# Cross-attention of a decoder block: key projections over three PSUM banks, a running maximum kept in PSUM, denominators summed in two rounded parts, and GpSimd and exponentials working on pairs of key tiles

### Which function is being tuned?

```python
q = (hidden_states @ Wq).reshape(B, Sq, H, D)            # B 16, Sq 56, H 16, D 128
k = (encoder_hidden_states @ Wk).reshape(B, Skv, H, D)   # Skv 1500, 128 channels in
v = (encoder_hidden_states @ Wv).reshape(B, Skv, H, D)
q = rmsnorm(q, gq)
k = rmsnorm(k, gk)
scores = jnp.einsum('bqhd,bkhd->bhqk', q, k) * scale
attn = jax.nn.softmax(scores, axis=-1)
out = jnp.einsum('bhqk,bkhd->bqhd', attn, v)
return out.reshape(B, Sq, H * D) @ Wo
```

### Which lines change?

- The projection's PSUM space goes from two pairs of banks to three single banks, handed back chunk by chunk. ScalarE squares the first chunk before the exponentials of the step, and the second after them.
- The freed bank holds the running maximum; only the last of the 12 goes to SBUF.
- GpSimd subtracts the maximum from two key tiles at a time, ScalarE exponentiates two at a time, and the denominators are added two tiles at a time and folded once per half. The shifts of phase 15 move from VectorE (three of four) to GpSimd, and the adds of phase 16 from VectorE (every other one) to GpSimd.
- The denominators are split into two rounded parts (ScalarE, then GpSimd), and the closing matmul becomes two matmuls of such parts; in phase 16 it stays as it was. It moves from the step with t = 6 to t = 8 (6 in the last half).
- The low part of the transposed context is written over the raw context. The context for two sequences ahead is therefore loaded in six parts, each behind the score matmuls that read its space, and the first MLP weights load one phase later.

```diff
-DEN_LAG = EXP_LAG + 1
+DEN_LAG = EXP_LAG + 2
+FOLD_LAG = DEN_LAG + 1
+ADDS = KT // 2
 PV_LAG = EXP_LAG + 3
-TD = 6
+TD = 8
+TD_LAST = 6
...
+def splits_den(ph, j):
+
+    return j >= 0 and ph.b != B and j % KT == TD - 2 and closes(ph, j + 2)
...
-def vector_shifts(ph, y):
-
-    return ph.b is not None and (ph.b == B - 1 and y % 4 != 3 or ph.b == B)
-
-
-def vector_adds(ph, y):
-
-    return ph.b is not None and ph.b == B and (y % 2 == 1 or y + DEN_LAG < 3)
+def lagged_pair(ph, j, lag):
+
+    y = lagged(ph, j, lag)
+    return y if y is not None and y % 2 == 0 else None
+
+
+def adds_done(ph, y):
+
+    half, k = y // KT, y % KT // 2
+    return ph.at(2 * ADDS, ADDS * half + max(k, 1))
+
+
+def vector_shifts(ph):
+
+    return ph.b == B
...
-        k_ps = ctx.enter_context(nc.psum_tensor("xa_k_ps", [P, 2, 2, 512], F32))
+        k_ps = ctx.enter_context(nc.psum_tensor("xa_k_ps", [P, 3, 512], F32))
+        max_ps = ctx.enter_context(nc.psum_tensor("xa_max_ps", [P, 512], F32))
...
+            def load_part(ph, c):
+
+                sp.wait_ge(s_done, pos_s(ph, KT + 2 * c + 1) + 1)
+                to = ph.shift(2)
+                src = a.ctxT[to.b] if to.b is not None else a.ctxT[bass.ds(to.at(1, 0), 1)].rearrange("o c k -> (o c) k")
+                sp.dma_start(ctxT_in[:, to.parity(), 2 * c:2 * c + 2, :].rearrange("c t p -> c (t p)"),
+                             src[:, 2 * c * KP:(2 * c + 2) * KP]).then_inc(part_loaded[to.parity()][c], 16)
...
-                    sp.dma_start(late.w1[:, :, :], a.w1T.rearrange("(k p) f -> p k f", p=P)).then_inc(late.w1_loaded, 16)
                 if ph.b == B:
                     sp.wait_ge(s_done, pos_s(Phase(B - 1), STEPS - 1) + 1)
+                    sp.dma_start(late.w1[:, :, :], a.w1T.rearrange("(k p) f -> p k f", p=P)).then_inc(late.w1_loaded, 16)
...
-                    y = lagged(ph, j, SHIFT_LAG)
-                    if y is not None and not vector_shifts(ph, y):
+                    y = lagged_pair(ph, j, SHIFT_LAG)
+                    if y is not None and not vector_shifts(ph):
                         if y % KT == 0:
                             pool.wait_ge(gmax_ready, ph.at(2, y // KT + 1))
-                        if ph.b == B - 1:
-                            pool.wait_ge(shift_done, ph.at(STEPS, y))
-                        pool.tensor_tensor(score_slot(y), score_slot(y), gmax[:, (y // KT) % 2, :],
-                                           ALU.subtract).then_inc(shift_done, 1)
-                    y = lagged(ph, j, DEN_LAG)
-                    if y is not None and y % KT and not vector_adds(ph, y):
-                        add_den(pool, ph, y)
+                        pool.tensor_tensor(score_pair(y), score_pair(y), gmax_pair(y), ALU.subtract
+                                           ).then_inc(shift_done, 2)
+                    y = lagged_pair(ph, j, DEN_LAG)
+                    if y is not None and y % KT:
+                        wait(pool, exp_done, ph.at(STEPS, y + 2))
+                        if y % KT == 2:
+                            wait(pool, den_done, ph.at(2 * ADDS, ADDS * (y // KT)))
+                            so_far = probs_pair(y - 2)
+                        else:
+                            wait(pool, den_done, ph.at(2 * ADDS, ADDS * (y // KT) + y % KT // 2 - 1))
+                            so_far = den2[:, :, :]
+                        pool.tensor_tensor(den2[:, :, :], probs_pair(y), so_far, ALU.add).then_inc(den_done, 1)
+                    y = lagged_pair(ph, j, FOLD_LAG)
+                    if y is not None and y % KT == KT - 2:
+                        before = Phase(ph.b, ph.pair, ph.i) if h else ph.shift(-1)
+                        if before.b is None or 2 * before.b + 1 - h >= 2:
+                            wait(pool, s_done, pos_d(before, 1 - h) + 1)
+                        wait(pool, den_done, ph.at(2 * ADDS, ADDS * (y // KT + 1) - 1))
+                        pool.tensor_tensor(den[:, :], den2[:, 0, :], den2[:, 1, :], ALU.add).then_inc(den_done, 1)
+                    if splits_den(ph, j - 1):
+                        pool.wait_ge(den_hi_ready, ph.at(2, h - 1))
+                        pool.tensor_tensor(den_lo[:, :], den[:, :], den_hi[:, :].bitcast(F32), ALU.subtract
+                                           ).then_inc(den_lo_ready, 1)
...
-                        wait(act, k_done, ph.at(STEPS, STEPS + j + 1))
+                        wait(act, k_done, ph.at(2 * STEPS, 2 * STEPS + 2 * j + 1))
                         wait(act, summed, ph.at(STEPS, STEPS + j - 1))
-                        k_cols = k_ps[0:KP, j % 2, :, :].rearrange("p k n -> p (k n)")
-                        for g in range(vector_heads(ph), UH):
-                            head = UH * (j % 2) + g
-                            own = k_cols[:, g * XD:(g + 1) * XD]
-                            act.activation(own, own, ACT.Square,
-                                           accum_out=ss[:, j // 2, head:head + 1])
-                        act.activation(squares(ph, j), k_cols[:, 0:vector_heads(ph) * XD], ACT.Square
+                        act.activation(squares(ph, j)[:, 0:4 * XD], k_ps[0:KP, (2 * j) % 3, :], ACT.Square
                                        ).then_inc(squared, 1)
...
-                    y = lagged(ph, j, EXP_LAG)
+                    y = lagged_pair(ph, j, EXP_LAG)
                     if y is not None:
-                        wait(act, shift_done, ph.at(STEPS, y + 1))
-                        wait(act, pv_done, ph.at(STEPS, y - NPR + 1))
-                        wait(act, den_done, ph.at(STEPS, y - NPR + 1))
-                        act.activation(probs[0:KP, y % NPR, :], score_slot(y), ACT.Exp).then_inc(exp_done, 1)
+                        wait(act, shift_done, ph.at(STEPS, y + 2))
+                        wait(act, pv_done, ph.at(STEPS, y - NPR + 2))
+                        if ph.b is None or STEPS * ph.b + y >= NPR:
+                            wait(act, den_done, adds_done(ph, y - NPR))
+                        act.activation(probs_pair(y), score_pair(y), ACT.Exp).then_inc(exp_done, 2)
+                    if ph.within(-1, 14):
+                        own = vector_heads(ph) - 4
+                        act.wait_ge(k_done, ph.at(2 * STEPS, 2 * STEPS + 2 * j + 2))
+                        for g in range(own, 4):
+                            head = UH * (j % 2) + 4 + g
+                            cols = k_ps[0:KP, (2 * j + 1) % 3, g * XD:(g + 1) * XD]
+                            act.activation(cols, cols, ACT.Square, accum_out=ss[:, j // 2, head:head + 1])
+                        act.activation(squares(ph, j)[:, 4 * XD:(4 + own) * XD],
+                                       k_ps[0:KP, (2 * j + 1) % 3, 0:own * XD], ACT.Square).then_inc(squared, 1)
+                    if splits_den(ph, j):
+                        act.wait_ge(den_done, ph.at(2 * ADDS, ADDS * (h - 1)))
+                        act.activation(den_hi[:, :], den[:, :], ACT.Copy).then_inc(den_hi_ready, 1)
...
-                        if t == 1:
-                            wait(dve, max_turned, ph.at(2, h - 1))
-                            dve.tensor_tensor(cmax[0:KP, h, :], score_slot(j), score_slot(j - 1), ALU.max
-                                              ).then_inc(max_done, 1)
-                        else:
-                            wait(dve, max_done, ph.at(2 * (KT - 1), (KT - 1) * h + t - 1))
-                            dve.tensor_tensor(cmax[0:KP, h, :], score_slot(j), cmax[0:KP, h, :], ALU.max
-                                              ).then_inc(max_done, 1)
+                        wait(dve, max_done, ph.at(2 * (KT - 1), (KT - 1) * h + t - 1))
+                        so_far = score_slot(j - 1) if t == 1 else max_ps[0:KP, 0:UW]
+                        if t == KT - 1:
+                            wait(dve, max_turned, ph.at(2, h))
+                        dve.tensor_tensor(cmax[0:KP, :] if t == KT - 1 else max_ps[0:KP, 0:UW], score_slot(j),
+                                          so_far, ALU.max).then_inc(max_done, 1)
...
-                return three(k_ps[0:KP, j % 2, c, :], ctxT_hi[:, i, t, :], ctxT_lo[:, i, t, :],
+                return three(k_ps[0:KP, (2 * j + c) % 3, :], ctxT_hi[:, i, t, :], ctxT_lo[:, i, t, :],
...
-                        wait(pe, squared, ph.at(STEPS, STEPS + j - 1))
-                        project_k(ph, j, 0)
+                        wait(pe, squared, ph.at(2 * STEPS, 2 * STEPS + 2 * j - 2))
+                        project_k(ph, j, 0).then_inc(k_done, 1)
...
-                        pe.wait_ge(den_done, ph.at(STEPS, KT * (h - 1)))
+                        out = s_ps[:, bank_d(ph, h), 0:UW]
                         wait(pe, s_taken, pos_d(ph, h) - 1)
-                        pe.matmul(s_ps[:, bank_d(ph, h), 0:UW], ones[:, 0:1].broadcast_to([KP, P]), den[:, h, :],
-                                  start=True, stop=True).then_inc(s_done, 1)
+                        if ph.b == B:
```

(86 more changed lines are left out.)

### Where does the old version spend its time?

The page is one execution under the profiler, slowest core; times in us unless marked ns, Lnnn a source line. Parts: engine busy times, 40 slices in busy tenths (PEclk is TensorE's granted clock), DMA queues, the critical chain, the costliest instruction groups (busy, mean ns, idle before and its releaser), DMA issues. The chain is left out here.

```text
span 1399.5 us, 23607 instructions
## 1 busy us (share of the span) xinstructions
PE 1354.1 (97%) x6366; PEld 1023.8 (73%) x6366; DVE 1220.2 (87%) x1785; ACT 911.7 (65%) x2726; POOL 1104.4 (79%) x991
## 2 busy tenths in 40 slices
PE   7799799999999999999999999999999999999978
PEld 4678678777777777777777777777777777767658
DVE  5779789999998899988998999999889999997675
ACT  2645477777777777777777777777777777742342
POOL 3700013999999999999999999999999999985140
PEclk9899999999999999999999999999999999999989
DMA  7040010001010100000010101010101000020200
GB/s 240 32 161 1 25 45 9 14 12 34 9 37 14 33 17 28 21 25 23 21 27 18 28 16 30 16 31 14 33 12 36 9 22 1 23 91 1 62 1 27
DMA packets 17922, 45.52 MB, mean 33 GB/s; under 512 B 1600, under 2 KB 11968, under 8 KB 17040
## 3 DMA queue, kind: packets, MB, share of 16 engines
q1 hardware_dynamic: 17088, 44.24, 9.7%
q10 hardware_dynamic: 720, 0.10, 0.0%
HBM read 40.41 MB, written 3.93 MB: 32 GB/s over the span
## 5 line engine op out<-in xcount | busy, mean ns | idle before, releaser
L977 POOL TENSOR_TENSOR xa_scores<-xa_scores,xa_gmax 125x448 f32<-125x448 f32 x352 | 455.3, 1297 | 13.9 <-DVE xa_scores L1116 13.9
L1147 PE MATMUL xa_k_ps<-wk_parts,xa_ctxT_hi 128*125 128x512 f32 x768 | 436.9, 569 | 4.9 <-DVE wk_parts L1140 4.9
L888 POOL TENSOR_TENSOR xa_den<-probs,xa_den 125x448 f32<-125x448 f32 x311 | 414.2, 1332 | 26.1 <-ACT probs L1037 12.6
L1214 PE MATMUL xa_o_ps<-probs,xa_ctx_nat 125*128 125x448 f32 x768 | 351.9, 539 | 0.0
L1101 DVE TENSOR_TENSOR xa_cmax<-xa_scores,xa_cmax 125x448 f32<-125x448 f32 x320 | 340.3, 1063 | 0.7
L1090 DVE TENSOR_REDUCE xa_ss<-xa_sq 125x6 f32<-125x768 f32 x360 | 338.1, 939 | 0.0
L1016 ACT ACTIVATE xa_k_ps<-xa_k_ps 125x128 f32<-125x128 f32 x720 | 190.1, 264 | 189.7 <-PE xa_k_ps L1149 140.6
L1149 PE MATMUL xa_k_ps<-wk_parts,xa_ctxT_lo 128*125 128x512 f32 x768 | 304.2, 396 | 0.0
L1148 PE MATMUL xa_k_ps<-wk_parts,xa_ctxT_hi 128*125 128x512 f32 x768 | 303.9, 396 | 0.0
L1018 ACT ACTIVATE xa_sq<-xa_k_ps 125x768 f32<-125x768 f32 x360 | 288.0, 800 | 0.0
L1075 DVE TENSOR_TENSOR xa_scores<-xa_s_ps,xa_rk 125x448 f32<-125x448 f32 x384 | 236.5, 616 | 56.7 <-PE xa_s_ps L1149 47.1
(11 more groups left out here) (163 smaller groups left out, 1653.8 us busy)
## 6 DMA issues: line engine op xcount, KB each, us to landing
ctxT_in<-in_ctxT SPq DMA_DIRECT2D x16, 750.0 KB, 10.8
xa_ctx_nat<-in_ctx SPq DMA_DIRECT2D x16, 750.0 KB
qo<-in_xq_w SPq DMA_DIRECT2D x1, 2048.0 KB, 11.1
qo<-in_xo_w SPq DMA_DIRECT2D x1, 2048.0 KB, 20.7
vo_scratch<-qo SPq DMA_DIRECT2D x2, 1024.0 KB, 4.2
vo<-vo_scratch SPq DMA_DIRECT2D x1, 2048.0 KB, 8.1
xq_wkT<-in_xk_wT SPq DMA_DIRECT2D x4, 256.0 KB, 4.1
probs<-in_xk_w SPq DMA_DIRECT2D x1, 1024.0 KB, 8.8
```

Source lines behind the costliest of these rows:

```text
L888: eng.tensor_tensor(den[:, hy, :], probs[0:KP, y % NPR, :], den[:, hy, :], ALU.add).then_inc(den_done, 1)
L977: pool.tensor_tensor(score_slot(y), score_slot(y), gmax[:, (y // KT) % 2, :], ALU.subtract).then_inc(shift_done, 1)
L1147: pe.matmul(out, l_hi, r_hi, start=True, stop=False)
L1214: pe.matmul(o_ps[:, hy, 0:UW], ctx_nat[:, of.parity(), ty, :], probs[0:KP, y % NPR, :], start=(ty == 0), stop=(ty == KT - 1)).then_inc(pv_ ...
```

### How fast was the old version?

| what | value |
| --- | --- |
| time, median of 3 runs | 1399.74 us (1399.17 to 1405.49) |
| the profiled execution's own time | 1401.35 us |
| its span | 1399.5 us |
| TensorE matmul busy | 1354.1 us (97%) |
| VectorE busy | 1220.2 us (87%) |
| GpSimd busy | 1104.4 us (79%) |
| ScalarE busy | 911.7 us (65%) |
| mean granted TensorE clock | 0.986 |
| ScalarE busy from 230 to 296 us | 49.96 us of 66 |

### What was predicted before the run?

The prediction took TensorE to bound phases 1 to 14; 0.35 us saved in each of 30 closings, 10.5 us, gave 1399.7 - 10.5 = 1389.2 us. It predicted 1389.5 us, range 1383 to 1396 us.

### What happened to the run time?

The kernel needs nearly the same time, 0.39% less.

The changed kernel takes 1397.55 us (median of 11 runs, 1395.02 to 1399.31) where the kernel before takes 1401.73 us (11 runs, 1399.17 to 1405.49). The ratio on record is 0.9961 with a 95% interval of 0.9942 to 0.998; that of the two medians is 0.9970. So it is faster, by 4.2 us (0.3%) by the medians; the forecast was 10.5 us.

The account below looks back on a forecast made before the run.

Parts of the forecast that it names:

- the two rounded parts are ready a step ahead: At the closing matmuls: both rounded parts of the denominators were claimed ready a step ahead; no time was given for it.
- The gain itself: Closings in phases 1 to 15, two halves each: 0.75 us becomes 0.40 us, gaining 0.35 us 30 times, 10.5 us.
- That TensorE bounds the steady phases: Phases 1 to 14: TensorE's matmuls follow without a gap, waiting 0.4 us in all for ScalarE's projection banks.
- work taken off VectorE and GpSimd is worth nothing there: Phases 1 to 14: work moved or shortened on VectorE, GpSimd and ScalarE is off the path that sets the end.
- The strongest counter-case: ScalarE hands a chunk back late, 0.05 us in 360 steps: 18 us, 1407 us; 0.08 for slower by over 0.5%.
- a microsecond or two: The start and the last two phases were allowed to move this much either way.
- That GpSimd keeps up in phase 15 because TensorE's output products hold that phase: Phase 15: GpSimd, at 1297 ns a shift, keeps up with the returned shifts, as TensorE's early output products hold the phase.

### Why was the prediction wrong?

**The main cause.** The closing matmul of each half was split into two matmuls of rounded parts, a high one made by ScalarE and a low one made by GpSimd. The forecast was 1389.5 us, 10.5 us less than before, with a range up to 1396 us; the change brought 1397.55 us, 4.2 us less by the medians. It fell short because TensorE had to wait for the low part of the denominators, which stood in GpSimd's queue behind a pair add of 2.1 us. With the low part taken ahead of that add, and nothing else altered, the kernel took 1389.53 us instead of 1397.55 us. The wait fell in six closings of thirty: the five first halves behind the loop's back-edge (177.30 us together, 173.12 us with the order mended) and the one in the first half of phase 15 (33.40 us against 29.71 us). The first five cost 4.2 us together. The last cost 3.7 us for a wait of 1.81 us: in the 4 us behind it the granted clock was 0.65.

That this run meets the predicted 1389.5 us so closely is in part luck. Two things that the forecast had no size for nearly offset each other inside it: one stretch of phase 0 loses 2.2 us, and the two stretches into and through the first half of phase 15 gain 3.4 us.

**The step that failed: "the two rounded parts are ready a step ahead".** For the high part it was right: it was ready 3.22 us ahead of its matmul in an ordinary half, and a step is 2.76 us. For the low part it was never worked out from the order of GpSimd's own instructions: in the step before the closing GpSimd runs the low part of the queries (1.15 us), then a pair add (2.12 us), then the low part (1.15 us), and in an ordinary half it ended 0.24 us ahead of its matmul (562.53 and 562.77 us). The slack was a tenth of a step. Where GpSimd was late none was left, and TensorE waited 0.62 us in each of five closings and 1.81 us in a sixth.

**The gain itself was right.** A closing was forecast to get 0.35 us shorter; it got 0.34 us shorter, from 1.18 to 0.84 us between the last score matmul and the second projection matmul. The half as a whole gained 0.36 us (764.51 to 756.54 us over 22 halves). With the float32 closing put back and the rest as changed, the kernel took 1401.4 us, the same as before (1401.06 us beside it), and an ordinary half 34.74 us, as before (34.75 us): in the ordinary halves the gain is all of the closing. The Trainium skill ("FP8 and Floating Point Precision", TensorE Precision Notes) says that a true float32 matmul makes four passes through the array; the trace agrees: the float32 closing cost 0.75 us for 448 columns (1.18 less the 0.43 of an ordinary place), a rounded one 0.20 us, a ratio of 3.7.

**That TensorE bounds the steady phases was right**, and so was that work taken off VectorE and GpSimd is worth nothing there: VectorE was busy for 181 us less and GpSimd for 113 us less, and without the rounded closing the ordinary halves were no shorter than before.

**The strongest counter-case, ScalarE handing a bank back late, did happen, but in few places.** It was priced at 0.05 us in each of 360 steps, 18 us in all. The waits of TensorE's weight loads for the squares of the second chunk rose from 0.4 to 7.1 us in the records, in twelve waits: two in phase 0 and ten in the five halves behind the loop's back-edge. The ordinary halves have none of them; for the squares of the first chunk they show gaps of 0.19 us between weight loads, as long as gaps there that no engine is behind. The place that costs most is phase 0, where the steps are short because no context product runs yet: a pair of exponentials waited 1.73 us for its pair of shifts, the squares stood behind it, and TensorE waited 1.65 us for the bank. That stretch lost 2.2 us; squaring ahead of the exponentials in that phase brought 1.5 us back, and the kernel to 1387.54 us. Behind the back-edge the same order of ScalarE's instructions holds the weights of one matmul for 0.6 to 0.8 us in each of the five halves. With the low part early these halves are still 0.23 us longer than ordinary ones, 1.2 us in all; no run took this wait away, so that it is the whole of the rest is not shown.

**The last phases moved more than "a microsecond or two".** The half into phase 15 gained 1.58 us. The half behind it lost 1.85 us, but gained 1.84 us against before once the low part came early (29.71 against 31.55 us). There TensorE had waited for VectorE in the kernel before:

```profile
1235.64 0.64 PE L1164 MATMUL xa_o_ps<-xa_ident,xa_cmax 125*112 125x125 f32 x4 [1.00 <-DVE xa_cmax L1101]
...
1238.68 0.65 PE L1172 MATMUL xa_o_ps<-xa_ident,xa_qmax 112*125 112x112 f32 x4 [1.05 <-DVE xa_qmax L1082]
```

The changed kernel has neither wait. The maximum in PSUM and the shifts handed to GpSimd both freed VectorE; which of the two did it was not separated.

**That GpSimd keeps up in phase 15 because TensorE's output products hold that phase was right only in part.** In the kernel before VectorE held TensorE up there, as the two waits show. In the changed kernel GpSimd was busy for all of the 10 us from 1244 to 1254 us, and its low part came too late by 1.81 us. With the low part early GpSimd was as busy, but TensorE had no gap there.

### What carries over to other kernels?

When a product is added to another engine's queue for a consumer that runs without gaps, its slack is read from that queue in program order, with the longest instruction ahead of it and in the worst iteration (loop entry, the shortest steps), not from the number of steps between them. Merging two small operations into one raises what a later, urgent instruction may have to stand behind, here from 1.33 us (the mean of a single add) to 2.12 us; put the urgent one first. A slack that is just enough in most iterations shows as a rare wait: look for the few long iterations before thinking of a general slowdown.

### What did the runs show of the hardware?

At the loop's back-edge VectorE has an idle stretch that no instruction in the profile explains ("issue"). Its timeline in the changed kernel, at the start of phase 4:

```profile
471.49 0.62 DVE L1124 TENSOR_TENSOR xa_scores<-xa_s_ps,xa_rk 125x448 f32<-125x448 f32 x1 [2.12 <-issue]
```

In the kernel before, the same place shows 1.26 us on VectorE and 1.38 us on ScalarE, both put down to "issue" too, and TensorE did not feel it (34.71 us for that half, 34.75 for others). In the changed kernel the idle time of ScalarE there (1.68 us) is put down to TensorE's scores and that of GpSimd (3.96 us) to ScalarE. TensorE's own matmuls have no gap there; it paid only later in the half, where GpSimd's and ScalarE's queues had no slack.

A wait of 1.81 us on TensorE, in a phase in which it had streamed at full clock (1.00 in the windows), was followed by 4 us at a mean granted clock of 0.65, and the half lost 3.7 us, twice the wait. The waits of 0.62 us in the steady phases show no such drop, nor does the one of 1.65 us in phase 0 (the granted clock is 1.00 in the windows around them); what set the case of 1.81 us apart is not shown.

The running maximum, an operation of VectorE on two 125x448 float32 operands, took 1063 ns on average with both in SBUF and 619 ns with one in PSUM:

```profile
L1148 DVE TENSOR_TENSOR xa_max_ps<-xa_scores,xa_max_ps 125x448 f32<-125x448 f32 x288 | 178.4, 619 | 0.6
```

GpSimd ran two-input operations from SBUF at the same time in both kernels. The Trainium skill ("SBUF — State Buffer", Who interferes with whom) states that a VectorE instruction with two SBUF inputs contends with a GpSimd instruction that reads SBUF, and one with at most one SBUF input, outside the modes that use both port pairs, does not. The trace agrees: the group's mean fell by 444 ns. Nor is the source in PSUM faster by itself. In the kernel before, the 15 maxima of this group that ran while GpSimd was idle took 619 ns on average, and the 265 that it overlapped nearly from end to end took 1134 ns. The changed kernel's first maximum of a half still reads two tiles from SBUF. Here it is once beside a pair add of GpSimd and once with GpSimd idle:

```profile
474.03 2.11 POOL L1007 TENSOR_TENSOR xa_den<-probs,xa_den 125x896 f32<-125x896 f32 x1
474.95 1.68 DVE L1148 TENSOR_TENSOR xa_max_ps<-xa_scores 125x448 f32<-125x448 f32 x1
```

```profile
544.67 0.62 DVE L1148 TENSOR_TENSOR xa_max_ps<-xa_scores 125x448 f32<-125x448 f32 x1
```

GpSimd paid as well: in the kernel before, a shift took 1145 ns with no maximum beside it and 1326 ns with one. The fall from 1297 to 1060 ns a tile is thus in part the end of this contention and in part the joining of two operations into one.
